# A graph network in four layers: the edge MLP's first product in fp32 over row halves, a third of its edges computed in layer 0, and no fill products there

## The chip, the cores and the metric

The kernel runs on one core of a Trainium2 chip. The metric is the time of one execution on the device in microseconds (us). Three runs of the kernel before took 5209.72 to 5213.06 us, with a median of 5211.41 us.

## What is computed

Four graph layers run one after the other over the same graph: 6250 nodes of 256 features, 106250 edges sorted by destination. Each layer normalises the node features, gathers a row of 256 for every edge's source, forms a message, sums messages by destination and updates the nodes. In short form:

```python
h = relu(layernorm(x)); x = x + layer0(h)   # message = edge_weight * h[src]
h = relu(layernorm(x)); x = x + layer1(h)   # message = (h @ W2.T)[src]
h = relu(layernorm(x)); x = x + layer2(h)   # message = relu(h[src] + edge_emb)
h = relu(layernorm(x)); x = x + layer3(h)   # message from h[src], edge_sh and an MLP of edge_rbf
# layer 2, per edge, from 64 raw features and one gate value:
e = relu(raw @ W_e1.T + b_e1) @ W_e2.T + b_e2
edge_emb = (e * (clip(polarity, 0, 1) + 0.01)) @ W_le.T + b_le
```

Nothing of `edge_emb` depends on the nodes, nor does the MLP of `edge_rbf` in layer 3. The kernel multiplies `W_e2` by `W_le` beforehand, so that layer 2 has two products for an edge: A = raw with `W_e1`, and Z = relu(A) with the combined weight.

## The kernel before

**Iterations, groups, slots.** The edges are cut into 49 iterations of 17 tiles of 128 edges, and an iteration into six groups, k = 0 to 5, of 3, 3, 3, 3, 3 and 2 tiles (`GROUPS`). Each layer goes through the 49 iterations. The order of the work is written out by hand for each engine (`pe_edges`, `ve_edges`, `act_edges`); within an iteration each engine has one slot per group, and in a slot it also does a piece of the update of one block of 128 nodes: `node(2k)` and `node(2k+1)` run what `PE_PARTS`, `ve_parts` and `ACT_PARTS` put at that position. Engines take their instructions strictly in this order and wait on semaphores.

**What all layers do for a group.** GpSimd gathers the rows of the 3 tiles by indirect DMA (`pool_edges`, L509) into `rows`, which has room for one iteration: the gather of group k for the next iteration waits for this iteration's sum of group k (`summed`). VectorE makes a 0/1 matrix of 32 destinations (`ve_hot`, L960; in layer 0 L967 multiplies it by the edge weight). TensorE multiplies it with the rows (`pe_sum`, L579: one product per tile, each in its own 32 columns of the array). ScalarE copies the partial sums out of PSUM (`act_parts`, L1374), TensorE adds the tiles' parts (`pe_fold`, L600), and VectorE adds the result to `acc` (`ve_add`, L986). `ps_parts` has one buffer, so the sum of the next group waits for the copy of the last.

**Layers 0 and 1** also compute the MLP of layer 3: 3 stages on TensorE (`pe_mlp`, L624) and ScalarE (Silu, L1348 and L1350), one third of it in layer 0 and two thirds in layer 1, stored to DRAM. In both, `pe_keep_warm` (L778) issues bf16 products on zeros before each group's sum, 4 in layer 0 and 2 in layer 1 (`WARM`). They have no reader.

**Layer 2** computes A and Z for each group. A is split in two exact parts: ScalarE rounds the raw features (`act_x_hi`, L1365), VectorE writes the remainder into the lower 64 partitions (`ve_x_lo`, L994), and TensorE multiplies the stacked 128 rows with the rounded weight and with its remainder (`pe_a`, L634 and L635, 2 halves of the output). ScalarE applies the relu twice, rounded and in full (`act_relu_a`, L1388 and L1389, both halves). VectorE takes the difference (`ve_r_lo`, L1000). TensorE then computes Z, 7 products for each tile of 128 edges (`pe_z`, L647 to L652), into one of two PSUM buffers; VectorE gates it and adds it to the gathered row (`ve_msg`, L1015), which frees the buffer; ScalarE takes the relu of the message (`act_relu_msg`, L1394). `pe_a` and the relus run one group ahead of `pe_z`.

## Time and profile before

| what | us |
|---|---|
| median of three runs | 5211.41 |
| the profiled execution's own time | 5210.93 |
| its span, first to last instruction | 5209.1 |
| TensorE busy in the span | 4451.0 (85%) |
| GpSimd busy | 3210.4 (62%) |
| VectorE busy | 2859.2 (55%) |
| ScalarE busy | 2260.2 (43%) |

Busy time is an average over four layers with different limits, so the views below are read by layer. A matmul in fp32 is two records in the trace. Records of matmuls include their passage through the array and overlap, so the distance between starts, not the length, is what one costs in a stream.

### The profile page before, as it was taken

How to read it: one execution, taken by the hardware profiler on the slowest of the kernel's cores; microseconds unless marked ns; L12 is line 12 of the kernel's file. 1: busy time of each engine (PE TensorE's matmuls, PEld its weight loads, DVE VectorE, ACT ScalarE, POOL GpSimd, SP SyncE). 2: the span in 40 equal slices, each digit the busy share in tenths (PEclk: the TensorE clock that was granted, in tenths of full speed). 3: DMA queues.
4: the chain of work that ended last, by engine and by line, in shares of the span. 5: the costliest groups of instructions: out<-in, count | busy, mean ns of one | idle time of the engine just before them, and what ended most of it. 6: DMA issues, size and time to landing. Idle time of an engine off the chain costs nothing.

```text
span 5209.1 us, 117164 instructions
## 1 busy us (share of the span) xinstructions
PE 4451.0 (85%) x30257; PEld 2963.8 (57%) x30257; DVE 2859.2 (55%) x7958; ACT 2260.2 (43%) x4902; POOL 3210.4 (62%) x3346
## 2 busy tenths in 40 slices
PE   2898899997999999979999999999996888888883
PEld 1444444443444444457777777777775666666662
DVE  5333333332222222246666666666666888888886
ACT  2455455443444444446666666666661111111110
POOL 0777777776777777755444444444445767777671
PEclk7888888887888888889999999999997888888886
DMA  5454554444555555543333333333333555555552
GB/s 188 138 143 142 143 143 142 143 142 133 164 163 164 163 164 164 163 136 114 113 113 112 114 114 114 115 111 114 112 111 114 156 149 151 148 152 146 154 148 80
DMA packets 470943, 715.29 MB, mean 137 GB/s; under 512 B 154099, under 2 KB 363636, under 8 KB 470772
## 3 DMA queue, kind: packets, MB, share of 16 engines
q0 software_dynamic: 159936, 436.95, 29.6%
q1 hardware_dynamic: 185300, 142.92, 9.6%
q10 hardware_dynamic: 125664, 134.92, 8.1%
q8 instruction: 18, 0.29, 0.0%
q14 instruction: 25, 0.20, 0.0%
HBM read 598.82 MB, written 115.61 MB: 137 GB/s over the span
## 4 chain that ended last, share of the span: by engine, by line
PE 44%; issue 16%; POOL 10%; DVE 10%; DMA 10%; ACT 4%; DVEq 3%; SPq 1%; ACTq 1%; POOLq 0%
POOL rows L509 10%; DMA rows<-table,idx 5%; PE ps_fold L600 5%; PE ps_sum L579 5%; PE ps_edge L624 4%; PE ps_edge L778 3%; PE ps_edge L652 3%; PE ps_edge L651 3%; PE ps_edge L650 3%; PE ps_edge L647 2%; PE ps_node L525 2%; PE ps_sum L588 2%; DMA arena<-in_rbf 2%; PE ps_node L526 2%; PE ps_sum L583 2%
## 5 line engine op out<-in xcount | busy, mean ns | idle before, releaser
L509 POOL DMA_INDIRECT rows<-table,idx x3332 | 3208.1, 963 | 1813.9 <-issue 1016.2
L1374 ACT COPY parts<-ps_sum 96x256 f32<-96x256 f32 (+1 forms) x1176 | 427.8, 364 | 1797.0 <-PE ps_sum L588 983.0
L600 PEld LDWEIGHTS ps_fold<-stacked,parts 96*128 96x128 f32 (+1 forms) x4704 | 674.6, 206 | 461.8 <-issue 378.5
L600 PE MATMUL ps_fold<-stacked,parts 96*128 96x32 f32 (+1 forms) x4704 | 755.5, 285 | 140.7 <-DVE acc L986 117.1
L986 DVE TENSOR_TENSOR acc<-acc,ps_fold 128x64 f32 x1176 | 260.1, 221 | 829.4 <-PE ps_fold L600 752.9
L579 PE MATMUL ps_sum<-rows,hot 128*32 128x256 f32 x4998 | 613.2, 428 | 44.7 <-DMA rows<-table,idx 44.2
L624 PE MATMUL ps_edge<-arena,m_sums 128*128 128x384 f32 (+1 forms) x882 | 493.1, 676 | 129.4 <-DMA arena<-in_rbf 129.1
L778 PE MATMUL ps_edge<-zeros,ident 128*128 128x512 bf16 x1764 | 570.4, 439 | 0.0
L1015 DVE SCALAR_TENSOR_TENSOR rows<-ps_edge,ew,rows 128x256 f32<-128x256 f32 x833 | 384.9, 481 | 227.1 <-PE ps_edge L652 218.4
L652 PE MATMUL ps_edge<-wc_hi,split 128*128 128x256 f32 x1666 | 468.3, 281 | 0.0
L651 PE MATMUL ps_edge<-wc_lo,split 128*128 128x256 f32 x1666 | 468.2, 281 | 0.0
L650 PE MATMUL ps_edge<-wc_hi,split 128*128 128x256 f32 x1666 | 466.9, 280 | 0.0
L647 PE MATMUL ps_edge<-bc,ones 128*128 128x256 f32 x833 | 268.6, 322 | 158.8 <-DVE rows L1015 156.5
L1394 ACT ACTIVATE rows<-rows 128x768 f32<-128x768 f32 (+1 forms) x294 | 238.5, 811 | 372.7 <-DVE rows L1015 372.7
L579 PEld LDWEIGHTS ps_sum<-rows,hot 128*32 128x32 f32 x4998 | 138.3, 113 | 415.2 <-issue 385.4
L1388 ACT ACTIVATE split<-ps_edge,be 128x384 fp32r<-128x384 f32 (+1 forms) x590 | 329.0, 558 | 88.8 <-PE ps_edge L652 87.1
L1350 ACT ACTIVATE arena<-ps_edge 128x384 f32<-128x384 f32 x441 | 216.0, 491 | 293.0 <-PE ps_edge L624 292.1
L1389 ACT ACTIVATE arena<-ps_edge,be 128x384 f32<-128x384 f32 (+1 forms) x590 | 330.7, 561 | 0.0
L960 DVE TENSOR_TENSOR hot<-iota,rel 128x96 f32<-128x96 f32 (+1 forms) x1176 | 290.5, 252 | 65.7 <-issue 45.7
L778 PEld LDWEIGHTS ps_edge<-zeros,ident 128*128 128x128 bf16 x1764 | 184.7, 117 | 234.4 <-issue 154.1
L650 PEld LDWEIGHTS ps_edge<-wc_hi,split 128*128 128x128 f32 x1666 | 315.6, 189 | 0.0
L651 PEld LDWEIGHTS ps_edge<-wc_lo,split 128*128 128x128 f32 x1666 | 315.5, 189 | 0.0
(192 smaller groups left out, 7299.5 us busy)
## 6 DMA issues: line engine op xcount, KB each, us to landing
r<-arena ACTq DMA_DIRECT2D x294, 192.0 KB
r_sb<-r SPq DMA_DIRECT2D x294, 192.0 KB
rows<-table,idx POOLq DMA_INDIRECT x3332
arena<-in_raw SPq DMA_DIRECT2D x496, 96.0 KB
h_t_in<-h_t ACTq DMA_DIRECT2D x196, 128.0 KB
h_t<-h_new_t ACTq DMA_DIRECT2D x147, 128.0 KB
table<-t_out ACTq DMA_DIRECT2D x98, 128.0 KB
arena<-in_rbf SPq DMA_DIRECT2D x147, 48.0 KB
```

The source lines that it names most:

```text
L509: pool.indirect_dma_start(rows[:, t, :], None, table[l], bass.IndirectOffsetOnAxis(ap=idx[:, t:t + 1], axis=0)).then_inc(rows_in[k], 16)
L579: mm = pe.matmul(part(j), hot[:, t0 + j, :], rows[:, t0 + j, :], start=True, stop=True, skip_group_check=True)
L600: mm = pe.matmul(ps_acc[:, c, :], parts[0:n * WIN, k % 2, c * P:(c + 1) * P], stacked[0:n * WIN, :], start=True, stop=True, skip_group_che ...
L624: pe.matmul(ps_edge[:, m % 2, 0:MW], w[:, :], src, start=True, stop=True).then_inc(mlp_mm[stage], 1)
L647: pe.matmul(z, rounded(ones[:, :]), rounded(bc3[:, :]), start=True, stop=False)
L650: pe.matmul(z, rounded(r_hi[:, k % 2, c, cols]), rounded(wc_hi[:, c, :]), start=False, stop=False)
L651: pe.matmul(z, rounded(r_hi[:, k % 2, c, cols]), rounded(wc_lo[:, c, :]), start=False, stop=False)
L652: mm = pe.matmul(z, rounded(r_lo[:, k % 2, c, cols]), rounded(wc_hi[:, c, :]), start=False, stop=(c == 1))
L778: pe.matmul(ps_edge[:, 3, :], ident[:, 0:P // 2].bitcast(BF16), zeros[:, :, :].rearrange("p c n -> p (c n)").bitcast(BF16), start=True, st ...
L1015: ve.scalar_tensor_tensor(out=rows[:, t, :], in0=ps_z[:, t % 2, :], scalar=ew[:, bass.ds(i * TPI + t, 1)], in1=rows[:, t, :], op0=ALU.mult ...
L1374: act.copy(parts[0:n * WIN, k % 2, :], ps_parts[0:n * WIN, :]).then_inc(parts_out, 1)
L1389: act.activation(r_full[:, c, 0:n * P], ps_edge[:, c, 0:n * P], ACT.Relu, bias=be1[:, c:c + 1]).then_inc(r_done, 1)
```

## The change

1. `pe_a` multiplies the raw features as they are, in fp32. The 64 features lie twice, in partitions 0 to 63 and 64 to 127; output half c = 0 takes the upper copy and rows 0 to 63 of the array, c = 1 the lower ones. `act_x_hi` and `ve_x_lo` are gone, as are the rounded parts of `W_e1`.
2. Groups 1 and 4 (`EARLY`) have A, relu, Z and the gate computed in layer 0, in slots 3 and 5 and the slots after them (`EARLY_AT`), and the gated Z is stored to DRAM (`zg`). Layer 2 keeps groups 0, 2, 3 and 5 (`KEPT`); for 1 and 4 it loads `zg`, and VectorE adds it to the rows in one operation.
3. `WARM[0]` is 0: no products on zeros in layer 0. Layer 1 keeps its 2 for each group.
4. The gate values are prepared in setup in a tile of their own.

```diff
-WARM = (4, 2)
+EARLY = (1, 4)
+KEPT = (0, 2, 3, 5)
+EARLY_AT = {3: 0, 5: 1}
+WARM = (0, 2)
...
         def pe_a(pe, i, k):
-            pe.wait_ge(x_done, i * NG + k + 1 + NG)
+            pe.wait_ge(raw_in[k], i * 32 + 32)
             for c in range(2):
-                out = ps_edge[:, c, 0:n * P]
-                pe.matmul(out, rounded(we1_hi[:, c * P:(c + 1) * P]), rounded(x_t[:, k % 2, 0:n * P]), start=True, stop=False)
-                pe.matmul(out, rounded(we1_lo[:, c * P:(c + 1) * P]), rounded(x_t[:, k % 2, 0:n * P]),
-                          start=False, stop=True).then_inc(a_done, 1)
+                half = slice(c * C, (c + 1) * C)
+                pe.matmul(ps_edge[:, c, 0:n * P], we1[half, c * P:(c + 1) * P], raw[half, j, 0:n * P],
+                          start=True, stop=True).then_inc(a_done, 1)
+        def pe_early_a(pe, i, j):
+            pe.wait_ge(early_raw_in[j], i * 16 * 2 + 32)
+            pe.wait_ge(mlp_act[2], i + 1 + 2)
+            for c in range(2):
+                pe.wait_ge(early_r, (i * 2 + j) * 2 + c - 1 + 2)
+                half = slice(c * C, (c + 1) * C)
+                pe.matmul(ps_edge[:, c, 0:n * P], we1[half, c * P:(c + 1) * P], early_raw[half, j, 0:n * P],
+                          start=True, stop=True).then_inc(early_a, 1)
+        def pe_early_z(pe, i, j):
+            pe.wait_ge(early_lo_done, i * 2 + j + 1)
+            for t in range(3):
+                q = j * 3 + t
+                pe.wait_ge(early_z_read, i * 6 + q - 1 + 2)
+                z_products(pe, ps_z[:, q % 2, :], early_hi[:, :, cols], early_lo[:, :, cols]).then_inc(early_z, 1)
...
+            if l == 0 and not first:
+                pe_early_z(pe, i - 1, 1)
             for k in range(NG):
                 for stage, m in MLP_AT[l][k]:
                     pe_mlp(pe, l, i, stage, m)
-                if l == 2:
-                    pe_a(pe, *ahead(i, k + 1))
+                if l == 0 and k - 1 in EARLY_AT:
+                    pe_early_z(pe, i, EARLY_AT[k - 1])
+                if l == 0 and k in EARLY_AT:
+                    pe_early_a(pe, i, EARLY_AT[k])
+                if l == 2 and k in KEPT:
+                    pe_a(pe, *next_kept(i, k))
                     pe_z(pe, i, k)
...
+        def ve_early_gate(ve, i, j):
+            ve.wait_ge(zg_out[j], i * 16 + 16)
+            for t in range(3):
+                ve.wait_ge(early_z, i * 6 + j * 3 + t + 1 + 2)
+                ve.tensor_scalar(zg[:, j, t, :], ps_z[:, (j * 3 + t) % 2, :], gate[:, bass.ds(i * TPI + GROUPS[EARLY[j]][0] + t, 1)], None,
+                                 ALU.mult).then_inc(early_z_read, 1)
...
+            if k in EARLY:
+                j = EARLY.index(k)
+                ve.wait_ge(zg_in[j], i * 16 + 16)
+                ve.tensor_tensor(rows[:, t0:t0 + n, :], rows[:, t0:t0 + n, :], zg[:, j, 0:n, :], ALU.add).then_inc(zg_read, 1)
+                return
...
+        def act_early_r(act, i, j):
+            act.wait_ge(early_z, i * 6 + j * 3 + 2)
+            for c in range(2):
+                act.wait_ge(early_a, (i * 2 + j) * 2 + c + 1 + 4)
+                relu_twice(act, c, n, early_hi[:, c, 0:n * P], early_full[:, c, 0:n * P]).then_inc(early_r, 1)
...
+                if l == 0 and k in EARLY_AT:
+                    act_early_r(act, i, EARLY_AT[k])
+                if l == 0 and k == 1 and not first:
+                    act_zg_out(act, i - 1, 1)
+                if l == 0 and k == 5:
+                    act_zg_out(act, i, 0)
```

On TensorE, layer 0, from the sum of group 3 in slot 3 to the sum of group 4 in slot 4 (`ps_sum` is a sum, `ps_fold` the fold, `ps_node` the node update, `ps_edge<-zeros` the fill), before:

```order
L579 MATMUL ps_sum<-rows,hot 32x256 x3
L600 MATMUL ps_fold<-stacked,parts 128x32 x2
L525 MATMUL ps_node<-w_all,h_t_in 128x256
L526 MATMUL ps_node<-w_all,h_t_in 128x256
L525 MATMUL ps_node<-w_all,q_t 128x256
L526 MATMUL ps_node<-w_all,q_t 128x256
L778 MATMUL ps_edge<-zeros,ident 128x512 x4
L570 REGISTER_ALU
L572 REGISTER_ALU
L579 MATMUL ps_sum<-rows,hot 32x256 x3
L600 MATMUL ps_fold<-stacked,parts 128x32 x2
```

and now, from the node update in slot 4 (the 21 products of Z for group 1 stand right ahead of it) to the A product of group 4 in slot 5:

```order
L570 MATMUL ps_node<-w_all,h_t_in 128x256
L571 MATMUL ps_node<-w_all,h_t_in 128x256
L570 MATMUL ps_node<-w_all,q_t 128x256
L571 MATMUL ps_node<-w_all,q_t 128x256
L615 REGISTER_ALU
L617 REGISTER_ALU
L624 MATMUL ps_sum<-rows,hot 32x256 x3
L645 MATMUL ps_fold<-stacked,parts 128x32 x2
L714 ISA
L716 MATMUL ps_edge<-early_sb,we 128x384
L714 REGISTER_ALU
L716 MATMUL ps_edge<-early_sb,we 128x384
```

The fill products are gone, the node update stands behind a whole Z, and the A product of group 4 behind the sum and fold of slot 4.

On VectorE, layer 0, at the start of an iteration, from the third one-hot matrix (`hot`) on, before:

```order
L960 TENSOR_TENSOR hot<-iota,rel 128x96
L967 TENSOR_TENSOR hot<-hot,ew 128x96
L960 TENSOR_TENSOR hot<-iota,rel 128x96
L967 TENSOR_TENSOR hot<-hot,ew 128x96
L1211 TENSOR_LOAD base_i
L1213 TENSOR_LOAD base_i
L1214 ISA
L986 ISA
L986 TENSOR_TENSOR acc<-acc,ps_fold 128x2x32
L960 TENSOR_TENSOR hot<-iota,rel 128x96
```

and now:

```order
L1043 TENSOR_TENSOR hot<-iota,rel 128x96
L1050 REGISTER_ALU
L1050 TENSOR_TENSOR hot<-hot,ew 128x96
L1309 ISA
L1309 TENSOR_LOAD base_i
L1311 ISA
L1311 TENSOR_LOAD base_i
L1312 ISA
L1088 REGISTER_ALU
L1090 ISA
L1092 ISA
L1092 TENSOR_SCALAR early_sb<-ps_edge,gate 128x256
```

The three gate operations of group 4 (`early_sb<-ps_edge,gate`, the first of them shown) have come in behind all three matrices and the loads of the window starts (`TENSOR_LOAD base_i`), ahead of everything else of the slot.

On TensorE, layer 2, behind Z of group 0, before:

```order
L600 MATMUL ps_fold<-stacked,parts 128x32 x2
L698 REGISTER_ALU
L692 MATMUL ps_tp<-ident,y 128x128 x2
L567 ISA
L570 REGISTER_ALU
L579 MATMUL ps_sum<-rows,hot 32x256 x2
L629 REGISTER_ALU
L632 ISA
L634 MATMUL ps_edge<-split,we_hi 128x384
L635 MATMUL ps_edge<-split,we_lo 128x384
L632 REGISTER_ALU
L634 MATMUL ps_edge<-split,we_hi 128x384
```

and now:

```order
L765 MATMUL ps_tp<-ident,y 128x128 x2
L612 ISA
L615 REGISTER_ALU
L624 MATMUL ps_sum<-rows,hot 32x256 x2
L642 REGISTER_ALU
L645 MATMUL ps_fold<-stacked,parts 128x32 x2
L570 MATMUL ps_node<-w_all,y_t 128x256
L571 MATMUL ps_node<-w_all,y_t 128x256
L612 ISA
L615 ISA
L617 REGISTER_ALU
L624 MATMUL ps_sum<-rows,hot 32x256 x3
```

The A and Z of group 1 are gone, so the fold and the second node product of slot 1 follow the sum of slot 0 directly, and the A product after the next sum is two instructions instead of four.

## Rows read from the trace of the kernel before

**Rows 1.** Windows of layers 0 to 3; columns: window, length, busy (x) by engine, clock, DMA.

```profile
140.00:1160.00 1020.00, 921.93 (x4632) 438.70 (x4632) 372.41 (x1406) 499.28 (x935) 774.45 (x807) 0.85 0.50 142
1180.00:2240.00 1060.00, 956.38 (x4436) 475.03 (x4437) 289.39 (x1065) 445.39 (x917) 783.80 (x821) 0.81 0.56 160
2320.00:3880.00 1560.00, 1409.54 (x10241) 1163.95 (x10241) 1058.08 (x2592) 1032.52 (x2265) 764.49 (x805) 1.00 0.39 114
3960.00:5100.00 1140.00, 971.23 (x9917) 762.75 (x9918) 933.32 (x2422) 178.38 (x564) 804.62 (x820) 0.87 0.52 151
```

**Rows 2.** Source view, VectorE: first and last start of layer 0's and layer 2's operation.

```profile
L967 DVE TENSOR_TENSOR hot<-hot,ew x294: 224/259/332, 120.3 to 1175.4; 128x96 f32<-128x96 f32 x147
...
L994 DVE TENSOR_TENSOR split<-arena,split x297: 421/555/557, 2287.2 to 3909.9; 64x384 fp32r<-64x384 f32 x149
```

**Rows 3.** Timeline, layer 0, gather and sum of one group; columns: start, length, operation.

```profile
702.90 0.95 POOL L509 DMA_INDIRECT rows<-table,idx  x1 [0.30 <-issue]
...
704.70 0.63 PE L579 MATMUL ps_sum<-rows,hot 128*32 128x256 f32 x6 [0.33 <-DMA rows<-table,idx]
```

**Rows 4.** Timeline, layer 2, TensorE, full clock.

```profile
3000.67 0.34 PE L647 MATMUL ps_edge<-bc,ones 128*128 128x256 f32 x1
...
3002.50 0.39 PE L647 MATMUL ps_edge<-bc,ones 128*128 128x256 f32 x1
...
3003.43 0.53 PE L600 MATMUL ps_fold<-stacked,parts 96*128 96x32 f32 x4
...
3003.89 0.63 PE L579 MATMUL ps_sum<-rows,hot 128*32 128x256 f32 x6
...
3011.39 0.44 PE L634 MATMUL ps_edge<-split,we_hi 128*128 128x384 f32 x1
...
3012.20 0.28 PE L647 MATMUL ps_edge<-bc,ones 128*128 128x256 f32 x1
```

**Rows 5.** Waits of layer 2, 2400 to 3800 us: total, times, longest.

```profile
PE ps_edge L647 <- DVE rows L1015: 134.4, 127, 1.4
```

**Rows 6.** Timeline, layer 0, TensorE; the last of them at the low clock.

```profile
700.41 0.89 PE L624 MATMUL ps_edge<-arena,m_sums 128*128 128x384 f32 x2
...
705.73 0.68 PE L525 MATMUL ps_node<-w_all,h_t_in 128*128 128x256 f32 x2
...
707.54 1.03 PE L778 MATMUL ps_edge<-zeros,ident 128*128 128x512 bf16 x4
...
719.57 1.65 PE L624 MATMUL ps_edge<-arena,m_sums 128*128 128x384 f32 x2
```

**Rows 7.** Timeline, layer 0, VectorE at the start of an iteration.

```profile
710.72 0.26 DVE L960 TENSOR_TENSOR hot<-iota,rel 128x96 f32<-128x96 f32 x1 [0.30 <-issue]
...
713.69 0.15 DVE L1117 TENSOR_SCALAR small<-small 128x1 f32<-128x1 f32 x1 [1.12 <-issue]
```

**Rows 8.** Groups by line: ScalarE and VectorE; columns: count, busy us, mean ns, idle before.

```profile
L1350 ACT ACT_TABLE_LOAD x143 | 183.5, 1283 | 18.2 <-PE ps_edge L624 15.2
...
L1350 ACT ACTIVATE arena<-ps_edge 128x384 f32<-128x384 f32 x441 | 216.0, 491 | 293.0 <-PE ps_edge L624 292.1
...
L1374 ACT COPY parts<-ps_sum 96x256 f32<-96x256 f32 (+1 forms) x1176 | 427.8, 364 | 1797.0 <-PE ps_sum L588 983.0 <-PE ps_sum L579 795.0 <-issue 11.7
...
L1435 ACT ACTIVATE small<-small,eps 128x1 f32<-128x1 f32 x147 | 43.2, 294 | 42.9 <-DVE small L1070 41.8
...
L1443 ACT ACTIVATE h_new<-x_all,small 128x256 f32 (+1 forms) x147 | 87.3, 594 | 7.4 <-DVE small L1078 4.1 <-issue 0.3
...
L1388 ACT ACTIVATE split<-ps_edge,be 128x384 fp32r<-128x384 f32 (+1 forms) x590 | 329.0, 558 | 88.8 <-PE ps_edge L652 87.1 <-PE ps_edge L635 1.5
...
L1000 DVE TENSOR_TENSOR split<-arena,split 128x768 fp32r<-128x768 f32 (+1 forms) x295 | 267.4, 906 | 6.3 <-ACT arena L1389 2.2
...
L1015 DVE SCALAR_TENSOR_TENSOR rows<-ps_edge,ew,rows 128x256 f32<-128x256 f32 x833 | 384.9, 481 | 227.1 <-PE ps_edge L652 218.4
```

**Rows 9.** Timeline, layer 0, a store issued by ScalarE.

```profile
700.17 0.35 ACTq L1446 DMA_DIRECT2D table<-h_new  x1
```

More of the change, by code:

```diff
@@ L28 @@
 NODE_AT = 2
-WARM = (4, 2)
+EARLY = (1, 4)
+KEPT = (0, 2, 3, 5)
+NZ = len(KEPT)
+KEPT_FROM = [sum(GROUPS[k][1] for k in KEPT[:j]) for j in range(NZ)]
+ZT = sum(GROUPS[k][1] for k in KEPT)
+EARLY_AT = {3: 0, 5: 1}
+WARM = (0, 2)
 LAG = 2
@@ L95, in build @@
         ew = sb("ew", [P, T])
+        gate = sb("gate", [P, T])
         sh = sb("sh", [P, TPI, 4])
@@ L219, in build @@
         raw_in = [sem(f"raw_in{k}") for k in range(NG)]
-        x_hi_done = sem("x_hi_done")
-        x_done = sem("x_done")
+        early_raw_in = [sem(f"early_raw_in{j}") for j in range(len(EARLY))]
+        early_a = sem("early_a")
+        early_r = sem("early_r")
+        early_lo_done = sem("early_lo_done")
+        early_z = sem("early_z")
+        early_z_read = sem("early_z_read")
+        zg_out = [sem(f"zg_out{j}") for j in range(len(EARLY))]
+        zg_in = [sem(f"zg_in{j}") for j in range(len(EARLY))]
+        zg_read = sem("zg_read")
         r_lo_done = sem("r_lo_done")
@@ L382, in sp_edges @@
                              io["rbf"][bass.ds(i, 1), :, m * MW:(m + 1) * MW].rearrange("a p n -> p (a n)")).then_inc(rbf_in[m], 16)
+            if l == 0:
+                for j, k in enumerate(EARLY):
+                    t0, n = GROUPS[k]
+                    sp.wait_ge(early_a, (i * 2 + j) * 2 - 2 + 4)
+                    pass_waits(sp)
+                    for half in range(2):
+                        sp.dma_start(early_raw[half * C:(half + 1) * C, j, 0:n * P],
+                                     io["raw"][bass.ds(i, 1), :, t0 * P:(t0 + n) * P].rearrange("a p n -> p (a n)")).then_inc(early_raw_in[j], 16)
             if more:
@@ L426, in sp_edges_2 @@
                 sp_indices(sp, 1, i + 1, it + 1)
-            sp_raw(sp, i + 1, range(3))
+            sp_raw(sp, i + 1, KEPT[0:2] if left else KEPT[0:1])
+            if left:
+                sp_zg(sp, i + 1, 0)
             if left > 1:
@@ L430, in sp_edges_2 @@
             if left:
-                sp_raw(sp, i + 1, range(3, NG))
+                sp_raw(sp, i + 1, KEPT[2:])
+                sp_zg(sp, i + 1, 1)
         def sp_layer_2(sp):
@@ L443, in sp_layer_2 @@
                 sp_indices(sp, half, 0, a)
-            sp_raw(sp, 0, range(NG))
+            for j in range(2):
+                sp.wait_ge(zg_out[j], NI * 16 + 16)
+            sp_raw(sp, 0, KEPT)
+            for j in range(2):
+                sp_zg(sp, 0, j)
             sp_indices(sp, 0, 1, a + 1)
@@ new lines, in pe_z @@
+        def pe_z(pe, i, k):
+            j = KEPT.index(k)
+            pe.wait_ge(r_lo_done, i * NZ + j + 1 + 2)
+            for t in range(GROUPS[k][1]):
+                q = KEPT_FROM[j] + t
+                pe.wait_ge(z_read, i * ZT + last_use(q, 2, ZT) + 1 + ZT)
+                cols = slice(t * P, (t + 1) * P)
+                z_products(pe, ps_z[:, q % 2, :], r_hi[:, j % 2, :, cols], r_lo[:, j % 2, :, cols]).then_inc(z_done, 1)
+        def pe_early_a(pe, i, j):
+            n = GROUPS[EARLY[j]][1]
+            pe.wait_ge(early_raw_in[j], i * 16 * 2 + 32)
[5 more added lines that the diff above has]
+                          start=True, stop=True).then_inc(early_a, 1)
@@ L1012, in ve_msg @@
             ve.wait_ge(rows_in[k], (it + 1) * 16 * n)
-            for t in range(t0, t0 + n):
-                ve.wait_ge(z_done, i * TPI + t + 1 + TPI)
-                ve.scalar_tensor_tensor(out=rows[:, t, :], in0=ps_z[:, t % 2, :], scalar=ew[:, bass.ds(i * TPI + t, 1)],
-                                        in1=rows[:, t, :], op0=ALU.mult, op1=ALU.add).then_inc(z_read, 1)
+            if k in EARLY:
[3 more added lines that the diff above has]
+                return
+            for t in range(n):
+                q = KEPT_FROM[KEPT.index(k)] + t
+                ve.wait_ge(z_done, i * ZT + q + 1 + ZT)
+                ve.scalar_tensor_tensor(out=rows[:, t0 + t, :], in0=ps_z[:, q % 2, :], scalar=gate[:, bass.ds(i * TPI + t0 + t, 1)],
+                                        in1=rows[:, t0 + t, :], op0=ALU.mult, op1=ALU.add).then_inc(z_read, 1)
         def ve_u(ve, i, it, k, nw):
@@ L1253, in ve_edges @@
                     ve_r3_lo(ve, l, i, m)
+                if l == 0 and k - 1 in EARLY_AT:
+                    ve_early_gate(ve, i, EARLY_AT[k - 1])
+                if l == 0 and k == 0 and not first:
+                    ve_early_gate(ve, i - 1, 1)
                 if l == 3:
@@ L1267, in ve_edges @@
                 node(2 * k + 1)
+                if l == 0 and k in EARLY_AT:
+                    ve_early_lo(ve, i, EARLY_AT[k])
         def ve_close(ve, l):
+            if l == 0:
+                ve_early_gate(ve, NI - 1, 1)
             starts = load_starts(ve, NI, LAG)
@@ L1524, in act_edges @@
                     act_parts_behind(act, it, k, first)
-                    act_x_hi(act, *ahead(i, k + 3))
                     node(2 * k + 1)
```

193 lines of the change are left out of this document (102 added, 91 removed).

## The prediction

> **What bounds the kernel now.** I read the windows by layer first, to see which engine is full in which layer; then the first and last start of an operation of a layer, for the time of an iteration; then the timeline of one iteration, for who waits for whom; then the waits and the groups by line, for prices.
>
> Layer 0 has 49 iterations in 1175.4 - 120.3 us, 21.5 us each, and layer 2 has 49 in 3909.9 - 2287.2 us, 33.1 us each [rows 2]. A gather takes 0.95 us, and the next starts 0.30 us behind it [rows 3]. Seventeen of them are 21.25 us, so in layer 0 GpSimd sets the pace, and TensorE follows: the last gather of group 3 starts at 702.90, and its sum at 704.70 had waited for the rows [rows 3]. The buffer of a group is gathered again only after its sum, so TensorE could be some 15 us late (21.25 less 3.75 for a group's gathers and 1.8 from the last of them to the sum) before GpSimd felt it. A delay that comes once is free in layer 0. An iteration of TensorE, ScalarE and VectorE that takes over 21.25 us each time is not: then their chain sets the pace.
>
> Layer 2 is TensorE's: busy 90%, clock 1.00 [rows 1]. Work taken off it there is worth its full time, down to GpSimd's 21.25 us.
>
> **Layer 2, gain.** A group of three tiles costs TensorE 2.76 us for Z (3000.67 to 3003.43) and 0.81 for A (3011.39 to 3012.20) [rows 4]. Two groups leave: 2 x 3.57 = 7.1 us per iteration. What TensorE waits for VectorE inside Z is 134.4 us in 1400 us [rows 5], 42.3 iterations, so 3.2 us each. These waits are where VectorE does node work ahead of a group's messages. The one piece that waits for data (position 7, slot 3) now comes ahead of group 4, which has no Z, and the one at position 15 ahead of A and Z of group 2 with a sum between; I take half of the 3.2 as gone, 1.6. A new wait comes in: in slots 1 and 4 the fold follows the sum with no Z between, and the copy that it needs stands on ScalarE behind the message relu, which itself waits for the last gate operation. From the end of Z that is 0.48 for the gate, between 0.56 and 1.12 for the relu (768 columns, where 384 take 0.56; I take 0.84) and 0.36 for the copy [rows 8], 1.7 in all and some 1.9 with handovers, of which a fold and a sum cover 1.1: about 0.8 us, twice, 1.5 per iteration. The fp32 A product has no row. One fp32 product of 384 columns takes 0.89 [rows 6]. If the halves run together, A is 0.9 and costs 0.1 more than now; if one after the other, up to 1.8. In no case is it under the 0.81 of now, since its columns stream longer. I take them together, because the three products of a sum, each in its own quarter of the columns, take 0.63 [rows 4], where one full-width fp32 product of the same 256 columns takes 0.68 [rows 6]: parts of the array do work at once here. That row shows columns, not rows, so both ends stay. The Trainium skill (TensorEngine Tiling (Array Packing), Key Properties) says that different tiles can load and multiply in parallel, but that changing the tiling mode drains the engine. By that page the halves run together, and each A pays two drains.
>
> ScalarE loses its rounding and 8 of 24 relus per iteration, VectorE its remainders; neither bounds layer 2, so I give that nothing beyond the waits above. The sum: -7.1 - 1.6 + 1.5 + 0.4 = -6.8, and I round the doubt about dips of the clock in the Z-free slots in at 0.2: -6.6, to 26.5 us. Times 49: **-325 us**.
>
> **Layer 0, cost.** The new work is not large (42 Z products, 4 A products, 8 relus), and a reader of busy shares would call it hidden below the gathers. But it stands in a chain that goes once round every iteration, since each engine keeps its order. I follow it at full clock, from the relus of group 1:
> - slot 3 to slot 5: four relus at 0.56 less their overlap 2.1, remainder 0.91 [rows 8], Z 2.76 [rows 4], node product 1.81 (705.73 to 707.54) [rows 6], sum 0.63, fold 0.46 [rows 4], A of group 4 0.89 [rows 6]: 9.6.
> - to the next slot 0: relus 2.1, remainder 0.91; then VectorE's matrices and starts, 710.72 to 713.69, 2.97 [rows 7], and only then the first gate, 0.48 [rows 8]; the third Z tile waits for that gate's buffer, 0.93 [rows 4]; MLP product 0.89 [rows 6]: 8.3.
> - ScalarE alone, slots 0 to 2: Silu 0.49, table load 1.28, root 0.29, copy of parts 0.36, table load 1.28, Silu 0.49, h_new 0.59 and its store 0.35 [rows 9], copy 0.36, two Silus 0.98, copy of h and its store 0.7, copy 0.36 [rows 8]: 7.5. The next relus of group 1 stand right behind.
>
> That is 25.4, and 25.5 with handovers. It is over 21.25, so the lead of 15 us is used up within some four iterations, and from then on layer 0 runs at the chain. Without the new terms the same way round is under 18 us, which is why it does not show in the rows of before.
>
> Then the clock. In layer 0 it is 0.85 with the fill, in layer 1, with half of the fill, 0.81 [rows 1]; it has two levels, 1.2 and 2.4 GHz, so TensorE spends 30% and 38% of these layers at the lower one. At the lower one the MLP product takes 1.65 instead of 0.89 [rows 6]. Of the chain, 8.4 us are TensorE's (Z 2.76 and 0.93, node 1.81, sum and fold 1.09, A and MLP 1.78). If all of it ran low it would be 7.1 longer; if none, nothing. The fill (4 products in about 1 us [rows 6], six times an iteration) is gone, and the chain leaves TensorE idle for 1 to 2 us at a time ahead of both Z. I take half, 3.7: **29.2 us** an iteration, so 49 x (29.2 - 21.5) = **+377 us**. Its ends are 25.5 (+196) and 32.6 (+544).
>
> GpSimd is not slowed: layer 0 moves 142 GB/s [rows 1] x 21.5 = 3.05 MB an iteration, and 0.39 MB of raw and 0.79 MB of stored gates in 29.2 us make 145 GB/s. Layer 2 goes from 114 to about 157, and layer 1 runs at 160 today with the gathers at their pace. SyncE's added loads stand behind waits that are met an iteration earlier.
>
> **Once.** At the end of layer 0 the last Z and its gates come ahead of the last fold and so of the last node update: its length and the wait for the remainder, +8 us. Setup gains two operations on a small tile and loses two; nothing. Layer 1 and layer 3 keep their order: nothing.
>
> Sum: 377 - 325 + 8 = +60. Against the profiled execution (5210.93, its span 5209.1, and half a us below the median 5211.41) this gives **5271 us**. About 0.2% (10 us) is what a measurement of this kernel can tell from no change. The break-even is a layer 0 iteration of 28.0 us: (325 - 8) / 49 = 6.5 over 21.5.
>
> **The rivals.**
> 1. *The chain runs at full clock (faster).* Z and node product come in one dense piece of over 4 us, and the clock may be high where it matters. Then 25.5 us: +196 - 325 + 8 = -121, **5090**. It decides for faster as soon as the low level costs the chain under 2.5 us. For it: layer 3 has no fill and still 0.87 [rows 1]. Against it: layer 3's TensorE is far denser in products.
> 2. *Layer 0 stays with GpSimd.* If engines overlap more than I follow, 21.5 us stay: -325 + 8, **4894**. For it: ScalarE's and VectorE's busy shares, 49% and 37% [rows 1]. Against it: each link is an in-order queue or a single buffer.
> 3. *The halves don't run together.* Then A is up to 1.8: 3 x 0.89 + 0.6 = 3.3 us more in a layer 2 iteration, up to 160 us; in layer 0 the first half's relus cover the second half. **5430** at most.
>
> **Chances and range.** Forecast 45% (its own range 5160 to 5360), rival 1 22%, rival 2 12%, rival 3 14%, the rest (a wait that I have not seen, in either direction) 7%. The range 5060 to 5430 leaves out rival 2 and the ends. Faster by over 0.2%: rivals 1 and 2 and the low end of the forecast, 0.38. Within: 0.08. Slower: 0.54.
>
> **What would show it.** In the profile after: a layer 0 iteration (first to last start of its VectorE operation, over 49) of 27 to 31 us, with gathers that wait for sums and sums that no longer wait for rows; clock there under 0.82; the third Z tile starting right behind the first gate operation. In layer 2 an iteration of 25.5 to 27.5 us, the two A products starting about 0.1 us apart, folds of slots 1 and 4 waiting for the copy. The forecast is wrong if layer 0 stays near 21.5 us, or if the clock there is not below that of before.

## The result, and the profile after

The changed kernel takes 5454.3 us (median of 4 runs, 5435.5 to 5473.0), the kernel before 5211.7 in the same comparison: 1.0466 times as long, 95% interval 1.0426 to 1.0505. It is slower by 242 us, where 60 were forecast. The profiled execution took 5462.6 us, its span is 5460.7. One run of all the kernels in this document, e5's at 5387.0 us, is more than 1.5% above the fastest of its kernel and counts as slow; e5's other three have a median of 5321.6 us.

The windows of layers 0 to 3 after the change (columns as in [rows 1]):

```profile
140.00:1700.00 1560.00, 1328.23 (x5954) 867.55 (x5948) 592.35 (x1816) 692.82 (x1335) 798.93 (x826) 0.66 0.44 131
1780.00:2760.00 980.00, 897.72 (x4221) 446.18 (x4219) 275.72 (x1009) 426.17 (x871) 742.98 (x779) 0.82 0.57 164
2900.00:4120.00 1220.00, 1106.17 (x7470) 773.53 (x7468) 749.36 (x1918) 714.08 (x1521) 728.52 (x760) 0.93 0.52 152
4220.00:5380.00 1160.00, 990.30 (x10029) 775.14 (x10023) 941.51 (x2451) 182.44 (x578) 800.93 (x813) 0.86 0.51 148
```

The clock of layer 0 has fallen from 0.85 to 0.66, that of layer 2 from 1.00 to 0.93; layers 1 and 3 are as they were. The source view of VectorE gives the iterations:

```profile
L1050 DVE TENSOR_TENSOR hot<-hot,ew x294: 224/258/260, 121.4 to 1698.9; 128x96 f32<-128x96 f32 x147
...
L1113 DVE SCALAR_TENSOR_TENSOR rows<-ps_edge,gate,rows x539: 476/484/488, 2829.3 to 4159.5; 128x256 f32<-128x256 f32 x180
```

The second line's partner in the kernel before, by which layer 2 is measured in all that follows:

```profile
L1015 DVE SCALAR_TENSOR_TENSOR rows<-ps_edge,ew,rows x833: 472/483/487, 2293.9 to 3908.0; 128x256 f32<-128x256 f32 x167
```

Layer 0 takes 1577.5 us, 32.2 an iteration, where [rows 2] gave 21.5: +522 us. Layer 2 takes 1330.2, 27.1 an iteration, where this operation gave 32.9: -284 us. The spans differ by 251.6, so 13 us are left for everything else.

Who waits in layer 0, 300 to 1600 us (40 iterations; us in total, times, longest):

```profile
POOL rows L554 <- PE ps_sum L624: 450.2, 126, 6.8
...
DVE early_sb L1092 <- PE ps_edge L691: 269.1, 187, 2.2
...
DVE split L1083 <- ACT arena L1476: 147.9, 74, 2.5
PE ps_edge L687 <- DVE split L1083: 142.4, 80, 2.7
DVE acc L1069 <- PE ps_fold L645: 134.6, 113, 2.7
```

GpSimd waits for sums: it no longer paces the layer. TensorE waits for the remainder ahead of every early Z, 80 times, 1.8 us each. TensorE's timeline shows such a wait, and the two halves of A at full clock in layer 0 and in layer 2:

```profile
1010.40 0.92 PE L716 MATMUL ps_edge<-early_sb,we 64*128 64x384 f32 x4
1011.24 0.63 PE L624 MATMUL ps_sum<-rows,hot 128*32 128x256 f32 x6
...
1014.38 0.58 PE L687 MATMUL ps_edge<-bc,ones 128*128 128x256 f32 x1 [1.95 <-DVE split L1083]
...
1019.03 1.05 PE L570 MATMUL ps_node<-w_all,h_t_in 128*128 128x256 f32 x2
```

```profile
3505.54 0.92 PE L682 MATMUL ps_edge<-arena,we 64*128 64x384 f32 x4
3506.39 0.39 PE L687 MATMUL ps_edge<-bc,ones 128*128 128x256 f32 x1
...
3511.69 0.60 PE L645 MATMUL ps_fold<-stacked,parts 64*128 64x32 f32 x4 [1.27 <-DVE acc L1069]
```

Both fp32 products (four records) take 0.84 to 0.85 us up to the next start. One full-height product of 384 columns with a sum behind it takes the same from start to start, 0.84 (1034.89 to 1035.73 in this trace); the 0.89 of [rows 6] is the length of its record, and with that the 0.92 above is to be compared. So the halves run together. The Trainium skill (TensorEngine Tiling (Array Packing), Key Properties) says that tiles work in parallel and that a change of mode drains the engine; the first is what the rows show, and for drains there is next to no room, at 0.84 to 0.85 against 0.84. After the wait of 1.95 us, Z of a whole group takes 4.65 us (1014.38 to 1019.03), against 2.76 at full clock [rows 4].

The chain of waits, asked for one iteration of layer 0, shows the ring that paces it (start, length, what; from the gates of group 4 in slot 0 to Z of group 1 in slot 4):

```profile
1028.04 0.35 DVEq L1309
...
1029.75 0.49 DVE early_sb L1092
...
1031.39 0.85 PE ps_edge L671 x2
...
1032.77 1.24 ACT L1554
...
1034.63 1.26 ACT L1455
...
1036.65 0.61 ACT h_new L1562
...
1038.41 3.53 DMA h_t_in<-h_t
...
1042.21 0.43 DVE q_t L1146
...
1042.99 0.96 DVE split L1083
...
1044.00 0.58 PE ps_edge L687
```

L1554 is the root and L1455 the Silu, each with its table load. Then comes a step that my chain did not have: the transposed features of the block of 128 nodes that is updated are loaded into `h_t_in`, 3.53 us, VectorE's sum `q_t` waits for them, and the remainder for group 1 stands behind `q_t` in VectorE's queue. The load does not wait for the new state that this iteration stores, since it is issued first:

```profile
1038.41 0.36 ACTq L1521 DMA_DIRECT2D h_t_in<-h_t  x1
...
1039.52 0.34 ACTq L1577 DMA_DIRECT2D h_t<-h_new_t  x1
```

In layer 0 it reads what setup stored, and the store goes to another buffer, for layer 1. The load is late because ScalarE issues it in slot 2, behind the root, the Silus and `h_new`. In the iteration before this one the ring closes another way, in which TensorE's pieces ran at the low clock; the first experiment shows that way more clearly.

In layer 2, 2900 to 4100 us (44.2 iterations), the new waits of the folds (`PEld` is the load of the weights):

```profile
PEld ps_fold L645 <- ACT parts L1471: 148.1, 88, 1.8
...
PE ps_fold L645 <- DVE acc L1069: 108.2, 88, 1.3
```

TensorE loses 108.2 / 44.2 = 2.4 us an iteration there. The last one to be waited for is VectorE's add, which has the window starts and the remainder ahead of it, and not the copy of ScalarE that I had priced.

### The profile page after: what moved, and what is told of

Read it like the earlier page. It is cut to its first block, busy times and chain, and to the rows that moved or that the text cites. A ratio compares the mean times of both kernels' runs of the same rounds, so it can differ in the third digit from the quotient of the medians.

```text
span 5460.7 us, 114797 instructions
## 1 busy us (share of the span) xinstructions
PE 4594.1 (84%) x29081; PEld 3031.9 (56%) x29081; DVE 2796.6 (51%) x7757; ACT 2158.1 (40%) x4605; POOL 3225.4 (59%) x3346
## 3 DMA queue, kind: packets, MB, share of 16 engines
q0 software_dynamic: 159936, 436.95, 28.6%
## 4 chain that ended last, share of the span: by engine, by line
PE 49%; issue 9%; DVE 9%; DMA 5%; POOL 4%; DVEq 3%; ACT 2%; ACTq 1%; SPq 0%; POOLq 0%
PE ps_fold L645 6%; PE ps_sum L624 5%; PE ps_edge L671 4%; POOL rows L554 4%; PE ps_node L570 3%; PE ps_edge L691 3%; PE ps_edge L682 3%; PE ps_edge L690 3%; PE ps_edge L689 3%; PE ps_edge L687 3%; PE ps_sum L633 3%; PE ps_node L571 3%; DMA rows<-table,idx 3%; PE ps_sum L628 2%; PE ps_edge L737 2%
## 5 line engine op out<-in xcount | busy, mean ns | idle before, releaser
L624 PE MATMUL ps_sum<-rows,hot 128*32 128x256 f32 x4998 | 671.0, 466 | 37.7 <-DMA rows<-table,idx 32.5
L671 PE MATMUL ps_edge<-arena,m_sums 128*128 128x384 f32 (+1 forms) x882 | 547.0, 741 | 69.4 <-DMA arena<-in_rbf 69.2
L691 PE MATMUL ps_edge<-wc_hi,split 128*128 128x256 f32 x1666 | 536.4, 322 | 0.0
L690 PE MATMUL ps_edge<-wc_lo,split 128*128 128x256 f32 x1666 | 535.9, 322 | 0.0
L689 PE MATMUL ps_edge<-wc_hi,split 128*128 128x256 f32 x1666 | 534.5, 321 | 0.0
L687 PE MATMUL ps_edge<-bc,ones 128*128 128x256 f32 x833 | 322.9, 388 | 207.1 <-DVE split L1083 173.3
L1113 DVE SCALAR_TENSOR_TENSOR rows<-ps_edge,gate,rows 128x256 f32<-128x256 f32 x539 | 260.6, 484 | 352.1 <-PE ps_edge L691 324.7
L1455 ACT ACTIVATE arena<-ps_edge 128x384 f32<-128x384 f32 x441 | 215.5, 491 | 447.4 <-PE ps_edge L671 447.0
L691 PEld LDWEIGHTS ps_edge<-wc_hi,split 128*128 128x128 f32 x1666 | 386.2, 232 | 0.0
L690 PEld LDWEIGHTS ps_edge<-wc_lo,split 128*128 128x128 f32 x1666 | 386.0, 232 | 0.0
L689 PEld LDWEIGHTS ps_edge<-wc_hi,split 128*128 128x128 f32 x1666 | 384.3, 231 | 0.0
L687 PEld LDWEIGHTS ps_edge<-bc,ones 128*128 128x128 f32 x833 | 186.0, 223 | 348.2 <-issue 209.5
L1092 DVE TENSOR_SCALAR early_sb<-ps_edge,gate 128x256 f32<-128x256 f32 x294 | 138.3, 483 | 354.5 <-PE ps_edge L691 330.4
```

The source lines that it names most:

```text
L624: mm = pe.matmul(part(j), hot[:, t0 + j, :], rows[:, t0 + j, :], start=True, stop=True, skip_group_check=True)
L671: pe.matmul(ps_edge[:, m % 2, 0:MW], w[:, :], src, start=True, stop=True).then_inc(mlp_mm[stage], 1)
L687: pe.matmul(z, rounded(ones[:, :]), rounded(bc3[:, :]), start=True, stop=False)
L689: pe.matmul(z, rounded(hi[:, c, :]), rounded(wc_hi[:, c, :]), start=False, stop=False)
L690: pe.matmul(z, rounded(hi[:, c, :]), rounded(wc_lo[:, c, :]), start=False, stop=False)
L691: mm = pe.matmul(z, rounded(lo[:, c, :]), rounded(wc_hi[:, c, :]), start=False, stop=(c == 1))
```

## The experiments

Fifteen kernels ran, each against the kernel before (no kernel has the number 6). "Layer 0" and "layer 2" are us per iteration, from the first to the last start of the operations above, over 49; the clock is that of layer 0's window. The first row is the changed kernel.

| kernel | us | ratio to before, 95% | layer 0 | clock | layer 2 |
|---|---|---|---|---|---|
| changed kernel | 5454.3 | 1.0466 (1.0426 to 1.0505) | 32.2 | 0.66 | 27.1 |
| e1_fill_z | 5327.8 | 1.0227 (1.0211 to 1.0242) | 29.4 | 0.84 | 27.2 |
| e2_before_nofill | 5213.5 | 1.0005 (0.9996 to 1.0014) | 21.6 | 0.62 | 32.9 |
| e3_fp32_only | 5080.9 | 0.9744 (0.9730 to 0.9757) | 21.6 | 0.87 | 30.2 |
| e4_later_z | 5369.1 | 1.0294 (1.0278 to 1.0310) | 30.2 | 0.81 | 27.2 |
| e5_add_first | 5323.9 | 1.0255 (1.0204 to 1.0306) | 30.4 | 0.73 | 25.5 |
| e7_ve_order | 5493.2 | 1.0534 (1.0516 to 1.0552) | 33.3 | 0.66 | 26.7 |
| e8_ve_order_fill | 5293.7 | 1.0145 (1.0124 to 1.0167) | 29.0 | 0.87 | 26.9 |
| e9_fill_more | 5347.3 | 1.0261 (1.0246 to 1.0277) | 29.9 | 0.90 | 27.2 |
| e10_one_group | 5276.7 | 1.0113 (1.0096 to 1.0130) | 27.0 | 0.63 | 28.6 |
| e11_one_group_fill | 5127.3 | 0.9826 (0.9805 to 0.9847) | 24.1 | 0.91 | 28.6 |
| e12_one_group_fills | 5130.9 | 0.9832 (0.9816 to 0.9849) | 24.2 | 0.91 | 28.6 |
| e13_one_add_first | 5051.1 | 0.9702 (0.9686 to 0.9718) | 22.5 | 0.96 | 28.6 |
| e14_two_add_first | 5135.4 | 0.9859 (0.9843 to 0.9876) | 27.1 | 0.93 | 25.6 |
| e15_one_add_nofill | 5193.1 | 0.9969 (0.9958 to 0.9980) | 25.3 | 0.63 | 28.6 |
| e16_after_add_first | 5447.4 | 1.0461 (1.0444 to 1.0478) | 31.8 | 0.65 | 27.1 |

**The clock: fill ahead of the early Z.**

```diff
         def pe_early_z(pe, i, j):
+            for _ in range(12):
+                pe.matmul(ps_edge[:, 3, D:2 * D], ident[:, 0:P // 2].bitcast(BF16),
+                          zeros[:, 0, :].bitcast(BF16), start=True, stop=True)
             pe.wait_ge(early_lo_done, i * 2 + j + 1)
```

> The changed kernel with 12 bf16 products on zeros (256 columns, a result that nobody reads) ahead of each early Z, before TensorE waits for the remainder there; in the changed kernel it stands idle for about 2 us at these two places. Theory clock (most of the 242 us beyond no gain is TensorE running at its low level round the chain): granted clock of layer 0 rises from 0.66 to 0.80 or more, the layer 0 iteration falls from 32.2 us to 26 to 28.5, total 5220 to 5290 us. Rival (the chain's waits alone, the clock beside it): the products cost TensorE time in the chain or nothing, layer 0 stays at 32 us or more, total 5450 or above.

Measured: 5327.8 us, 29.4 us an iteration, clock 0.84. Products that nobody reads make the kernel 127 us faster, so the clock does cost time in the ring, 2.8 us an iteration. But it is less than the theory wanted, and its upper numbers, 28.5 and 5290, are missed. One turn of the ring, from Z of group 1 at 999.13 to the next at 1026.88, is 27.75 us though Z runs at full clock (the mean of all iterations is 29.4). Its middle, in the chain of waits:

```profile
1012.11 0.49 DVE early_sb L1095
...
1013.99 0.48 DVE early_sb L1095
...
1014.90 0.50 DVE x_all L1222
...
1015.54 0.44 DVE small L1168
...
1016.40 0.23 DVE acc L1072
...
1016.68 0.63 PE ps_fold L645 x4
1017.31 0.84 PE ps_edge L671 x2
1018.15 0.56 PE ps_sum L624 x6
1018.71 0.81 PE ps_fold L645 x4
1019.53 1.44 PE ps_edge L671 x2
1020.97 0.43 PE ps_tp L768 x2
1021.39 1.00 PE ps_sum L624 x6
1022.40 0.56 PE ps_fold L645 x4
1022.96 0.90 PE ps_edge L716 x4
```

This is the other way round: behind the gates VectorE does the layer norm's pieces (`x_all`, `small`) and only then the add, for which the fold of slot 0 waits, and with it everything in slots 0 to 3 up to A of group 1. From the end of the first gate (1012.60) to the end of A (1023.86) it is 11.3 us. Four pieces of it ran at the low clock: a fold in 0.81, the second MLP product in 1.44, `ps_tp` in 0.43 and a sum in 1.00 us, where the same pieces take 0.56, 0.84, 0.22 and 0.56 at full clock. That is 1.5 us of the turn.

**More fill.** Eight more such products ahead of the sums of slots 1 to 3.

> The changed kernel with the 12 fill products ahead of each early Z and 8 more of 256 columns ahead of the sums of slots 1, 2 and 3. Theory (at full clock throughout the ring of waits is 27 to 28 us long, where the prediction had 25.5): granted clock of layer 0 0.92 or more, 27 to 28.5 us an iteration, total 5210 to 5290. Rival A (the prediction's 25.5 us is right at full clock): 25 to 26 us, total 5130 to 5160. Rival B (the products cost more than the clock gives back): over 29.4 us, total over 5328.

Measured: clock 0.90, yet 29.9 us an iteration and 5347.3 us. Rival B: these products lie in the ring and cost more than the clock gives back. Rival A, the 25.5 us of the prediction at full clock, finds no support in either kernel, though neither ran wholly at full clock.

**The fill alone, in the kernel before** (`WARM = (0, 2)`).

> The kernel before without layer 0's four fill products ahead of each sum; nothing else. Theory (the fill's absence alone costs nothing while GpSimd paces layer 0, it only lowers the clock): layer 0 stays at 21.5 us an iteration, its clock falls from 0.85 to 0.6 to 0.75, total within 15 us of before. Rival (without the fill TensorE at its low level becomes late by itself): layer 0 over 22.5 us, total over 5260.

```profile
140.00:1160.00 1020.00, 857.01 (x3492) 452.00 (x3491) 373.32 (x1406) 496.98 (x934) 774.78 (x806) 0.62 0.50 142
```

The clock of layer 0 falls from 0.85 to 0.62, and the time stays (ratio 1.0005). While GpSimd paces the layer, a low clock costs nothing; the fill is worth something only when TensorE is in the ring. So undoing the fill did not by itself make the change slow.

**The first part alone.** The kernel before with A in fp32 over row halves; rounding, remainder and the split weight gone, all six groups in layer 2, layer 0 and its fill untouched.

```diff
-                pe.matmul(out, rounded(we1_hi[:, c * P:(c + 1) * P]), rounded(x_t[:, k % 2, 0:n * P]), start=True, stop=False)
-                pe.matmul(out, rounded(we1_lo[:, c * P:(c + 1) * P]), rounded(x_t[:, k % 2, 0:n * P]),
-                          start=False, stop=True).then_inc(a_done, 1)
+                half = slice(c * C, (c + 1) * C)
+                pe.matmul(ps_edge[:, c, 0:n * P], we1[half, c * P:(c + 1) * P], raw[half, k % 3, 0:n * P],
+                          start=True, stop=True).then_inc(a_done, 1)
```

> The kernel before with the first part alone: A in fp32 over row halves, all six groups in layer 2, layer 0 and its fill untouched. Theory (halves run together, ScalarE's rounding and VectorE's remainder of the raw input fall away beside TensorE): layer 0 21.5 us an iteration, layer 2 between 31.5 and 33.5 instead of 33.1, total 5130 to 5230 us. Rival (the halves run one after the other): 0.9 us more for each of six groups, layer 2 at 38 us, total 5450.

It does better than expected: 5080.9 us, layer 2 at 30.2. TensorE's waits in its layer 2, 2400 to 3700 us, which answer to [rows 5], are one row:

```profile
PE ps_edge L645 <- DVE rows L1010: 18.2, 43, 0.6
```

and in the waits of all engines over the same stretch VectorE waits for TensorE more than before, when it was 186.9 us in 1400:

```profile
DVE rows L1010 <- PE ps_edge L650: 340.4, 559, 1.5
```

What was 134.4 us of waiting in 1400 is 18.2 in 1300. VectorE loses six remainders of some 0.53 us an iteration, and with them nearly all of TensorE's 3.2 us of waiting go (0.4 are left). ScalarE loses its rounding in the same edit, so the two are not told apart. This part of the change is worth 2.7 of the 5.8 us that layer 2 gained, and it costs layer 0 nothing.

**Z one slot later**, group 1's in slot 5 and group 4's in slot 1 of the next iteration, with the gates.

```diff
-                if l == 0 and k - 1 in EARLY_AT:
-                    pe_early_z(pe, i, EARLY_AT[k - 1])
+                if l == 0 and k == 1 and not first:
+                    pe_early_z(pe, i - 1, 1)
+                if l == 0 and k == 5:
+                    pe_early_z(pe, i, 0)
```

> The changed kernel with each early Z one slot later (group 1's in slot 5, group 4's in slot 1 of the next iteration, behind that slot's MLP product) and the gates with them: relus and remainder then lie beside a sum and an MLP product. Theory chain (layer 0 is paced by the chain through relu, remainder and Z, and the low clock multiplies its TensorE parts): a layer 0 iteration of 21.5 to 25 us, total 4930 to 5110. Rival (the low clock and the amount of TensorE work pace layer 0, wherever Z stands): iteration over 29 us, total over 5300.

Measured: 30.2 us, so the theory as I had it falls; the hand-made chain said 25 at most. The rival's numbers hold, over 29 us and over 5300. The waits ahead of Z are gone, but in the chain of waits Z of group 4 has moved in front of the layer norm's last statistics, h_new, the load of the transposed features (3.29 us) that ScalarE issues behind it, and the node product, which wait behind its gates on VectorE. The clock rises to 0.81 without any fill; Z now follows other products without a pause.

**VectorE's add ahead of the remainder, in layer 2** (k = 0 and 3).

```diff
-                    if k in KEPT:
+                    if k in (2, 5):
                         ve_r_lo(ve, *next_kept(i, k))
...
                     ve_add(ve, l, it, k - LAG, 0, 1, starts[k])
+                if l == 2 and k in (0, 3):
+                    ve_r_lo(ve, *next_kept(i, k))
```

> The changed kernel; in layer 2 VectorE does the remainder of the group ahead behind the add of slots 0 and 3, no longer before it. Theory (the folds of slots 1 and 4 wait some 1.2 us each for that add, which stands behind the remainder): layer 2 falls by 1.5 to 2.4 us an iteration from 27.15, total 5335 to 5380 us. Rival (the folds then wait for ScalarE's copy instead, or Z waits for the remainder): under 0.5 us an iteration, total 5430 or above.

Layer 2 falls to 25.5 us, 1.7 less, which is the theory's number. Its reason is only the smaller part. TensorE's waits in layer 2 (2800 to 3900 us, 43.2 iterations) are now

```profile
PE ps_fold L645 <- DVE acc L1069: 48.7, 43, 1.2
PE ps_fold L645 <- ACT parts L1473: 38.2, 43, 0.9
```

so one fold of an iteration still waits for an add and the other for ScalarE's copy, as the rival had it: 2.0 us an iteration in place of 2.4. The other 1.3 us went together with the clock of layer 2, which rose from 0.93 to 0.98. The total fell by more, since layer 0, in which nothing was edited, ran its profiled execution at 30.4 us and clock 0.73 instead of 32.2 and 0.66. The runs of this kernel are at 5289.8, 5321.6, 5326.2 and 5387.0 us, and only layer 2's part, 83 us, is credited to the edit. (The medians give a ratio of 1.021 and not 1.0255; no reading rests on the difference.)

**VectorE rearranged in layer 0.** Window starts and the third one-hot matrix ahead of group 4's remainder, group 1's remainder ahead of `q_t`; window starts ahead of the first message in layer 2; e5's order. Then the same with the 12 fill products.

> The changed kernel with e5's order in layer 2, and VectorE's queue rearranged: the loads of the window starts ahead of the first message of a layer 2 iteration; in layer 0 the starts and the one-hot matrices of group 2 ahead of group 4's remainder (where VectorE waits 2.5 us for the relus), and group 1's remainder ahead of the node's sums, which wait for the transposed state's load. Theory (the ring of waits, read off the chain of waits of one iteration, is what lasts 32 us in layer 0, and VectorE's part of it can be hidden): layer 0 loses 2.5 to 4.5 us an iteration against 32.2 (27.7 to 29.7), layer 2 24.3 to 25.2 us, total 5130 to 5230. Rival (layer 0 is set by TensorE's clock and work, not by the ring): layer 0 stays at 30.4 to 32.2 us, total 5270 to 5350.

> The kernel just described with the 12 fill products ahead of each early Z. Theory (clock and ring order are separate costs and add up): layer 0 24.5 to 27 us an iteration, layer 2 24.3 to 25.2, total 4980 to 5100. Rival (they are the same loss, or another wait comes up behind them): layer 0 over 28 us, total over 5150.

Misses. Layer 0 got longer (33.3) and layer 2 lost over a microsecond of what e5 had won (26.7). The starts and matrices took 3.9 us (1030.6 to 1034.5 in the chain of waits) where VectorE had 2.5 us to wait, so the remainder and Z came later. With fill it is 29.0 us: the fill is again worth 4 us, the order nothing, and this kernel's rival is right (over 28 us, over 5150).

**One early group.** Group 4 back in layer 2 (three buffers for the relu's parts, since five groups are odd), nothing of it in layer 0; add of slot 0 ahead of the remainder in layer 2.

```diff
-EARLY = (1, 4)
-KEPT = (0, 2, 3, 5)
-EARLY_AT = {3: 0, 5: 1}
+EARLY = (1,)
+KEPT = (0, 2, 3, 4, 5)
+EARLY_AT = {3: 0}
```

> Only group 1 is worked in layer 0 (A in slot 3, Z in slot 4, gates stored), group 4 is back in layer 2, which now has five groups with A and Z; the add of slot 0 goes ahead of the remainder there. No fill in layer 0. Theory (the ring of waits is closed by the second group's relus, remainder, Z and gates between two iterations; it is 7 to 8 us shorter without them): layer 0 21.5 to 24 us an iteration, layer 2 27.3 to 28.3, total 4940 to 5080. Rival (any early Z at the low clock is what costs, in proportion to the groups moved): half of the 10.7 us that two groups cost, layer 0 about 27 us, total 5190 to 5240.

> The same with the fill of the kernel before (4 products of 512 columns) ahead of the sums of slots 0 to 3. Theory: if layer 0 is GpSimd's at 21.5 us already without fill, the fill changes nothing (within 15 us); if the ring paces it, the higher clock gives back up to 2 us an iteration. Rival (the fill delays TensorE more than the clock gives back): 20 us or more slower than without.

> The same with, in addition, 12 products of 256 columns ahead of the early Z. Theory: layer 0 at GpSimd's 21.5 us, clock 0.85 or more, total within 15 us of the better of the two others. Rival: more products than the wait ahead of Z holds, 10 to 50 us slower.

Without fill the rival has it: 27.0 us, half of the cost of two groups, at clock 0.63. The total, 5276.7, is above the rival's 5240, since layer 2 takes 28.6 and not 28.3 at most. With the old fill ahead of the sums of slots 0 to 3 it is 24.1 at 0.91, and 149 us less in all. So even a single early group closes a ring longer than GpSimd's 21.25 us, at either clock, through the same late add: in the chain of waits of e11 the fold of slot 0 waits for the add behind matrices, starts and layer norm (809.57 to 814.87), and in that of e10 it does so too (the add at 1003.28, the fold at 1003.55). The extra products ahead of Z change nothing.

**The add of slot 0 first of all.** Four kernels with the same edit: the changed kernel alone, the changed kernel with fill and e5's order, and one early group with and without fill.

```diff
+            if l == 0:
+                starts = load_starts(ve, i, NG)
+                if not first:
+                    ve_add(ve, l, it, -LAG, 0, 1, starts[0])
             if l < 3:
                 ve_hot(ve, l, it, 0, 0, 1)
...
-                if k >= LAG or not first:
+                if (k >= LAG or not first) and (l or k):
```

> The changed kernel with one thing moved: in layer 0 VectorE loads the window starts and does the add of slot 0 first of all in an iteration, ahead of the one-hot matrices, group 4's gates and the layer norm's statistics. Theory (in the chain of waits of layer 0 the fold of slot 0 waits for that add, and so do the MLP product, the sums and folds of slots 0 to 3 and A of group 1; the link that my chain left out): layer 0 2 to 4 us an iteration under 32.2, total 5250 to 5360. Rival (the way round over ScalarE's node work and the store and reload of the transposed state is as long, so that a shorter VectorE part gives nothing): layer 0 within 0.7 us of 32.2, total 5420 to 5490.

> The same with the 12 fill products ahead of each early Z and e5's order in layer 2. Theory: layer 0 26 to 27.5 us an iteration where the fill alone gave 29.4, layer 2 25.5, total 5080 to 5170. Rival (the second way round is as long at full clock): layer 0 28.5 to 29.4, total 5220 to 5265.

> Only group 1 early, fill ahead of the sums, and the add of slot 0 first. Theory: the ring of 24.1 us loses more than 2.6 us, so layer 0 is GpSimd's again at 21.5 to 22, total 4990 to 5030. Rival: layer 0 stays at 23.5 to 24.1 us, total 5100 to 5127.

> The same without any fill in layer 0. Theory (the clock matters only where the ring of waits is longer than GpSimd's 21.25 us): at the low clock this ring was 27.0 us, and loses 3 to 4, so 23 to 24 us, total 5080 to 5140, 60 to 120 above the kernel with the fill. Rival: 21.5 us without fill as well, total as with it.

In the changed kernel it gives nothing (31.8 against 32.2). That is the rival's number, but not its reason: at the low clock the chain of waits of this kernel runs from the third tile of Z through TensorE without a gap up to A of group 1, each sum 1.01 and each fold 0.99 us, so the fold no longer waits for the add. (What the expectation calls store and reload is, as shown above, the late load alone.) With the fill the theory holds: 27.1 us, 2.3 less than fill alone, 5135.4 us. Its chain of waits has lost the add, and runs the way that the prediction drew, from the first gate over the third Z tile and the MLP product to ScalarE's root, table loads and Silus, and back to TensorE:

```profile
816.00 0.49 DVE early_sb L1095
...
819.01 1.25 ACT L1563
...
822.71 1.65 PE ps_edge L671 x2
...
830.32 0.38 PE ps_edge L687
```

A turn (803.02 to 830.32) is 27.3 us, and 1.5 of it are again four pieces at the low clock: 1.65, 0.43, 1.01 and 0.61 us against 0.84, 0.22, 0.56 and 0.56.

With one group and fill it is 22.5 us and 5051.1, the fastest kernel here; the expected 5030 is missed by 21, since layer 0 is still 1.0 us above the 21.5 of before. Its ring now is the other one (h_new, the load of the transposed features in 3.69 us, `q_t`, remainder). Without fill it is 25.3 and 5193.1, above the expected 5140. The windows of layer 0 of these last two, with and without fill:

```profile
140.00:1150.00 1010.00, 865.93 (x5049) 493.23 (x5137) 446.31 (x1500) 548.57 (x1057) 757.08 (x771) 0.96 0.55 163
```

```profile
140.00:1150.00 1010.00, 894.06 (x3932) 548.54 (x3930) 399.77 (x1333) 491.72 (x942) 659.04 (x687) 0.63 0.49 145
```

## Why the prediction was wrong

The sign and the mechanism were right: layer 0 goes over from GpSimd to a ring of waits, and loses more than layer 2 gains. The number was 183 us too low and the result outside the range, because two terms of layer 0's sum were too small.

**Layer 0, +377 forecast, +522 measured.** The first step that failed is the chain, "That is 25.4, and 25.5 with handovers". I went from the first gate over the third Z tile and the MLP product straight to ScalarE's 7.5 us, 9.3 us in all. The chain of waits of e1 shows 11.3 there, because the third gate, the layer norm's pieces and the add stand on VectorE ahead of the fold of slot 0, and because part of it ran at the low clock. Its turn of 27.75 us without the 1.5 of low clock is an estimated 26.3. On the second way I left out `q_t`'s wait for the load of the transposed features, 3.5 us, and the remainder's place behind `q_t`. That way took 14.25 us in the changed kernel, from the first gate (1029.75) to Z (1044.00), with TensorE's pieces at full clock; with e1's 12.98 from Z to the first gate (999.13 to 1012.11) this makes an estimated 27.2. So at full clock the ring is 26.3 to 27.2 us, and the chain has 0.8 to 1.7 of the 3.0 us that were missing. The add's part is shown by e14: with the add moved the ring runs the way I had drawn, and 27.3 less 1.5 is 25.8 at full clock, beside my 25.5. The load's part is read from the chains only: no kernel issued it earlier, though in layer 0 its data lie ready and its buffer is free from the node product of slot 4 of the iteration before. In e1 and the changed kernel the two ways are nearly equally long (14.77 and 14.25 us from the first gate to Z).

**The clock, "I take half, 3.7".** This is the second step that failed. Of the measured 32.2 us, 5.0 to 5.9 are left for the clock, 1.3 to 2.2 more than I took. This division is an estimate from single turns of the ring. Measured are differences with and without fill: 2.8 us at two groups (e1), 4.8 where the add no longer stands in the way (e14 against e16), 3.0 and 2.7 at one group (e11 against e10, e13 against e15). They are lower bounds, since none of the kernels with fill was wholly at full clock. The low end of my range for it, nothing, was far off: rival 1, 22%, is refuted by the clock of 0.66. How the two terms combine was missed too: at the low clock TensorE's own pieces fill the ring, so that moving VectorE's add is worth 0.4 us, and 2.3 at the high one.

**Layer 2, -325 forecast, -284 measured.** The sum is near, its terms are not. A in fp32 with the VectorE work that it removes gives 2.7 us an iteration (e3), where I had +0.4 and counted 1.6 of saved waits on the moved groups. Moving two groups gives 3.1 more (30.2 to 27.1), where 7.1 less 1.5 stood. The folds' waits are 2.4 us and not 1.5, and end with VectorE's add and not with the copy. The clock fell to 0.93, which I had at 0.2; of the 1.7 us that e5 took back, 1.3 went with its rise to 0.98. The errors had opposite signs, so that the sum is near is in part luck.

**Once, +8 forecast, 13 left over.** GpSimd was not slowed, as forecast: a gather takes 967 ns on the mean, against 963 before.

**What would show it.** Gathers that wait for sums, a clock under 0.82 and the third Z tile right behind the first gate are there. The iteration of 27 to 31 us is missed by 1.2, and the folds of layer 2 wait for the add. Layer 2's 27.1 us is inside 25.5 to 27.5. Rival 2 and rival 3 are both refuted, the first by 32.2 us, the second by A's 0.85.

## What to carry to other kernels

Ask the chain of waits for a window of one iteration, not only for the whole span: it names every queue that the ring passes through. When new work is put into a layer that another engine paces, draw the ring through every in-order queue it touches, with the loads that are issued from these queues, and look for two rings of nearly the same length; shortening one then gives little. Take a change apart: here its first part alone was 2.6% faster, one moved group with fill ahead of four of six sums and the add of slot 0 first 3.0%, and all of it 4.7% slower.
